# Four weight pieces issued behind the seventh expert's scatter-adds, and the final norm's chunk loads gated on the adds alone

## The chip, the cores and the metric

The kernel runs on one Trainium2 chip with 8 NeuronCores. Each core computes one of the eight sequences of the batch on its own; nothing is exchanged. The metric is the device time of the slowest core in microseconds (us). The engines of a core are TensorE (PE in the rows), VectorE (DVE), ScalarE (ACT), GpSimd (POOL) and SyncE (SP). GpSimd and SyncE also issue DMA transfers: those of GpSimd run on one queue (software, q0), those of SyncE on another (hardware, q1), and both are carried out by the same 16 DMA engines.

## The reference

For each sequence x [2048, 1024], in float32:

```python
x = layernorm(x + linear_attention(x, Wq, Wk, Wv, Wo))
# expert-choice FFN, 8 experts, each picks its 512 best rows of the 2048
Sm   = softmax(x @ Wg.T)                 # [2048, 8]
G, I = top_k(Sm.T, 512)                  # per expert: weights and row numbers
ex   = x[I]                              # [8, 512, 1024]
h1   = gelu(ex @ W1 + b1)                # W1 [8, 1024, 4096]
out  = G[..., None] * (h1 @ W2 + b2)     # W2 [8, 4096, 1024]
y    = zeros.at[I].add(out)
x = layernorm(x + y)
```

## The kernel before

**Stages.** The attention and the first norm come first; they write the normalized rows to a buffer `x1acc` in HBM (float32, [2048, 1024]) and a bf16 copy to `x1b`. Then the eight experts run one after the other, `e` = 0 to 7, and each adds its result rows into `x1acc`. At the end `x1acc` is normalized into `out`.

**Weights.** An expert's weights are 16 pieces: eight of W1, four for the first half of W2's columns, four for the second. A piece is 2 MB of float32 in HBM, cast to bf16 on the way, and loaded in two DMAs of 512 KB (as counted in bf16) by `wload(gi)`, lines L354 and L355. `gi` counts the pieces over all experts, so 112 to 119 are W1 of expert 7, 120 to 123 its first half of W2, 124 to 127 its second half. They go to the 13 slots of `ring`; piece `gi` waits until piece `gi - 13` has been used. GpSimd issues them in one loop over `gi`, and issues two other things inside it: the gather of the next expert's input rows (L377), and `adds(e)` (L389), four indirect DMAs that add the 512 result rows of expert `e`, which stand in `outsb`, into `x1acc`. `adds(e)` waits for the evictions of that expert (`s_ev`) and for the adds before (`s_add`). It stands ahead of piece 13 + 16 (e + 1), so `adds(6)` stands ahead of piece 125.

**TensorE.** Per expert 256 matmuls of W1 (L633, four groups of eight per piece), then 256 of W2 (L672). In expert 7 piece 121 is first used when the second quarter of the first W2 half begins.

**The end.** The rows that expert 7 picked are treated apart from the rest. After its last weight load GpSimd waits for all adds (`s_add`, 64 x 7), and gathers expert 7's 512 rows from `x1acc` into `outsb` in four indirect DMAs (L434, counted on `s_row`). VectorE waits for `s_row`, adds the bias rows (L1063, four instructions), then takes the statistics of chunks 0 to 7 of 128 rows each (L1051 to L1053, counted on `s_fv`), the four evictions of expert 7's first half (L1086), chunks 8 to 15, and the four evictions of the second half. A chunk is loaded from `x1acc` by SyncE (L333) into `fb[c]`: chunks 0 and 1 in the buffer of gathered rows, 2 to 15 in slots of `ring` that expert 7 no longer needs. ScalarE normalizes each chunk in five instructions (L1220 to L1232), GpSimd stores it to `out` (L439), and when all 16 stores are in, the 512 rows of expert 7, normalized by VectorE (L1094) with the factor from ScalarE (L1236, L1239), are scattered over them (L444).

**Order around the change.** Each engine runs its instructions in the written order and waits on semaphores. SyncE's chunk loads stand behind one wait for `s_row`; the load of chunk c from 4 on waits for the statistics of chunk c - 4, and every second one for the ring slot's last use.

Of the kernel before, what the change touches and what calls it, by code (L numbers as in the profile page):

```python
# [23 lines left out]
NCH = 16  # L24
RING = 13
NPC = 16
MAGIC = float(0x5F3759DF)

C_TRIU, C_TRIS, C_EG, C_IDB, C_IOTA, C_PC, C_IOA, C_RST, N_CB = (
# [5 lines left out]
def build_program():  # L35
# [23 lines left out]
    with ExitStack() as st_:  # L59
# [6 lines left out]
        def sem(name):  # L66
            return st_.enter_context(nc.semaphore(name))
# [151 lines left out]
        s_add = sem("s_add")  # L219
        s_row = sem("s_row")  # L220
# [81 lines left out]
        @block.sync  # L302
        def _(sync):
            sync.dma_start(out=xf[0], in_=x_d[0]).then_inc(s_x[0], 16)
            sync.dma_start(out=cb[:], in_=cb_d).then_inc(s_cb, 16)
            sync.dma_start(out=wg_f[:], in_=wg_d).then_inc(s_wg, 16)
            sync.dma_start(out=cf[:], in_=cf_d).then_inc(s_cf, 16)
            sync.dma_start(out=wo_f, in_=wo_d).then_inc(s_wo, 16)
            for g in range(1, NG):
                sync.dma_start(out=xf[g], in_=x_d[g]).then_inc(s_x[g], 16)  # L310
            sync.dma_start(out=b2f, in_=b2_d).then_inc(s_b2, 16)
            sync.dma_start(out=b1f[:], in_=b1_d).then_inc(s_b1, 16)
            sync.dma_start(out=ci[:], in_=ci_d).then_inc(s_ci, 16)
            sync.dma_start(out=sel[:], in_=sel_d).then_inc(s_sel, 16)
            for cc in range(NCH):
                sync.wait_ge(s_x1, cc + 1)
                sync.dma_start(out=x1acc[128 * cc:128 * (cc + 1), :],
                               in_=xs[cc]).then_inc(s_xs[cc], 16)
                sync.wait_ge(s_cv, cc + 1)
                sync.dma_start(out=x1b_d[128 * cc:128 * (cc + 1), :],  # L320
                               in_=xb[cc % 4]).then_inc(s_xb[cc % 4], 16)

            sync.wait_ge(s_row, 64)
            for c in range(NCH):
                if c >= 4:
                    sync.wait_ge(s_fv, c - 3)
                if c >= 2 and c % 2 == 0:
                    k = c // 2 + 2
                    if k < 8:
                        sync.wait_ge(s_h, 32 * 7 + 4 * (k + 1))  # L330
                    else:
                        sync.wait_ge(s_wp, 6 * 7 + k - 7)
                sync.dma_start(out=fb[c], in_=x1acc[128 * c:128 * (c + 1), :]  # L333
                               ).then_inc(s_fld[c], 16)

        @block.gpsimd
        def _(gpsimd):
# [4 lines left out]
            def wload(gi):  # L342
                e, k = divmod(gi, NPC)
                if gi >= RING:
                    e_, k_ = divmod(gi - RING, NPC)
                    if k_ < 8:
                        gpsimd.wait_ge(s_h, 32 * e_ + 4 * (k_ + 1))
                    elif k_ in (11, 15):
                        gpsimd.wait_ge(s_o, 8 * e_ + 4 * (k_ // 4 - 1))
                    else:  # L350
                        gpsimd.wait_ge(s_wp, 6 * e_ + 3 * (k_ // 12) + (k_ - 8) % 4 + 1)
                src = w1_d[e, k] if k < 8 else w2_d[e, (k - 8) // 4, (k - 8) % 4]
                dst = ring[:, gi % RING, :]
                gpsimd.dma_start(out=dst[:, 0:2048], in_=src[0]).then_inc(s_w[gi % RING], 16)  # L354
                gpsimd.dma_start(out=dst[:, 2048:4096], in_=src[1]).then_inc(s_w[gi % RING], 16)  # L355
# [14 lines left out]
            def gather(e):  # L370
                gpsimd.wait_ge(s_id, e + 1)
                if e == 0:
                    gpsimd.wait_ge(s_y, NCH)
                    for i in range(4):
                        gpsimd.wait_ge(s_xb[i], 64)
                for s in range(4):
                    gpsimd.indirect_dma_start(  # L377
                        xg[:, s, :], None, x1b_d, IOA(idx[:, e, s:s + 1], 0),
                    ).then_inc(s_gat[s], 16)

            def adds(e):
                if e == 0:
                    for i in range(NCH):
                        gpsimd.wait_ge(s_xs[i], 16)
                else:
                    gpsimd.wait_ge(s_add, 64 * e)
                gpsimd.wait_ge(s_ev, 8 * (e + 1))
                for s in range(4):
                    gpsimd.indirect_dma_start(  # L389
                        x1acc, IOA(idx[:, e, s:s + 1], 0), outsb[:, s, :], None,  # L390
                        compute_op=ALU.add).then_inc(s_add, 16)
# [30 lines left out]
            gather(0)  # L422
            for gi in range(RING, E * NPC):
                e, k = divmod(gi - RING, NPC)
                if k == 0 and e > 0:
                    adds(e - 1)
                wload(gi)
                if e == 0 and k == 10:
                    gather(1)
                if 0 < e < 7 and k == 3:  # L430
                    gather(e + 1)
# [18 lines left out]
        def _(tensor):  # L450
# [168 lines left out]
            for e in range(E):  # L619
                tensor.wait_ge(s_exa, 2 * e + 2)  # L620
                tensor.wait_ge(s_exd, 2 * e + 2)
                for kk in range(32):
                    gi = e * NPC + kk // 4
                    if kk % 4 == 0:
# [40 lines left out]
                for hh in range(2):  # L665
                    bank = w2bank(e, hh)

                    def w2mm(q, s, fl):
                        gi = e * NPC + 8 + 4 * hh + q
                        wt = ring[:, gi % RING, :].rearrange("p (f d) -> p f d", f=8)  # L670
                        for f in fl:
                            mm_ = tensor.matmul(  # L672
                                bank[s],
                                h1[:, 512 * (8 * q + f) + 128 * s:512 * (8 * q + f) + 128 * (s + 1)],
                                wt[:, f, :], start=(q == 0 and f == 0), stop=(q == 3 and f == 7))
                        return mm_
# [634 lines left out]
```

## Time and profile before

| what | value |
|---|---|
| time, median of 3 runs | 1139.51 us (1138.07 to 1146.65) |
| profiled execution | 1140.23 us |
| its span, slowest core (core 2) | 1137.2 us |
| spans of the 8 cores | 1136.9, 1132.3, 1137.2, 1128.1, 1129.1, 1134.3, 1131.6, 1134.8 us |
| TensorE busy | 1016.2 us, 89% of the span |
| VectorE, ScalarE, GpSimd busy | 236.4, 322.5, 260.6 us |
| mean granted TensorE clock | 0.940 on core 2 |
| bytes of GpSimd's queue, of SyncE's queue | 170.55 MB, 30.41 MB |
| shares of the chain that ended last | PE 74%, DMA 9%, DVE 8%, no visible wait 4% |

The span runs from the first to the last instruction of a core; the profiled execution's time has 3.0 us around it. The rows further down are from this one execution, and their times count from the start of the span. "Landing" of a DMA is the time from its issue until its semaphore has counted it. The busy share of the DMA engines is a mean over 16 and can read slightly over 1.

### The profile page before, as it was taken

The numbers are of one execution on the slowest core, as the hardware profiler recorded it, in microseconds if no ns is written. First come the engines' busy times: TensorE is split into PE (matmuls) and PEld (weight loads), VectorE is DVE, ScalarE is ACT, GpSimd is POOL, SyncE is SP. The second block draws the span as 40 slices with busy tenths as digits, with TensorE's granted clock in tenths as the row PEclk, the third lists the DMA queues.
The fourth block names the chain that finished last, engine by engine and source line by source line (L and its number), as shares of the span: only waits on it lengthen the run. The fifth ranks groups of instructions, "written<-read, shape, count | busy, mean of one in ns | idle before, by whom it ended". The sixth has DMA issues, their size and how long they took to land.

```text
span 1137.2 us, 13892 instructions; the slowest of 8 cores (1128.1 to 1137.2 us)
## 1 busy us (share of the span) xinstructions
PE 1016.2 (89%) x5049; PEld 478.5 (42%) x5140; DVE 236.4 (21%) x606; ACT 322.5 (28%) x531; POOL 260.6 (23%) x367
## 2 busy tenths in 40 slices
PE   3868816899999999999999999999999999999960
PEld 2424313344444444444444444444444444444420
DVE  2354363641200120012001200120012001100473
ACT  2333302330243024302430243024302430242272
POOL 2322211112142123212411231123112311211012
PEclk9878656999999999999999999999999999999985
DMA  9999873779999999999999999999999999999593
GB/s 268 195 207 223 216 142 74 133 132 160 169 163 187 174 169 161 184 172 173 164 183 173 172 163 180 174 173 163 179 177 174 158 180 178 167 164 184 186 363 144
DMA packets 55798, 201.84 MB, mean 177 GB/s; under 512 B 6564, under 2 KB 7076, under 8 KB 55220
## 3 DMA queue, kind: packets, MB, share of 16 engines
q0 software_dynamic: 47280, 170.55, 86.8%
q1 hardware_dynamic: 8452, 30.41, 7.7%
q8 instruction: 42, 0.69, 0.2%
q14 instruction: 24, 0.20, 0.1%
HBM read 298.05 MB, written 37.75 MB: 295 GB/s over the span
## 4 chain that ended last, share of the span: by engine, by line
PE 74%; DMA 9%; DVE 8%; issue 4%; ACT 1%; POOL 1%; DVEq 0%; SPq 0%; ACTq 0%; POOLq 0%
PE yA L633 32%; PE yB L672 17%; PE b L672 9%; PE yA L672 8%; DMA x1acc<-outsb,idx 4%; PE b L534 3%; DMA h<-x 2%; DVE cmp L1023 1%; DMA ring<-x1acc 1%; DMA outsb<-x1acc,idx 1%; PE b L569 1%; PE b L459 1%; PE b L468 1%; PE yA L519 0%; DVE outsb L1086 0%
## 5 line engine op out<-in xcount | busy, mean ns | idle before, releaser
L633 PE MATMUL yA<-exg,ring 128*128 128x512 bf16 x2001 | 447.5, 380 | 3.9 <-DVE exg L1005 1.4
L633 PEld LDWEIGHTS yA<-exg,ring 128*128 128x128 bf16 x2048 | 199.5, 98 | 241.1 <-issue 4.2
L1194 ACT ACTIVATE h<-yA,b1f 128x512 bf16<-128x512 f32 x256 | 175.9, 687 | 289.8 <-PE yA L633 281.5
L354 POOL DMA_DIRECT2D ring<-w x128 | 73.3, 572 | 624.9 <-PE yA L633 262.6
L672 PE MATMUL yB<-ring,h 128*128 128x512 bf16 x941 | 215.0, 379 | 1.0
L672 PEld LDWEIGHTS yB<-ring,h 128*128 128x128 bf16 x960 | 93.9, 98 | 113.0
L672 PE MATMUL b<-ring,h 128*128 128x512 bf16 x571 | 129.6, 379 | 0.3
L672 PE MATMUL yA<-ring,h 128*128 128x512 bf16 x495 | 113.7, 379 | 0.9
L1086 DVE SCALAR_TENSOR_TENSOR outsb<-yB,G,gb 128x512 f32<-128x512 f32 x28 | 21.0, 751 | 395.3 <-PE yB L672 381.3
L1214 ACT ACTIVATE gb<-b2bc,G 128x512 f32<-128x512 f32 x56 | 38.7, 716 | 171.0 <-DVE outsb L1086 171.0
L672 PEld LDWEIGHTS b<-ring,h 128*128 128x128 bf16 x576 | 56.4, 98 | 68.0
L355 POOL DMA_DIRECT2D ring<-w x128 | 74.0, 578 | 0.9 <-issue 0.9
L672 PEld LDWEIGHTS yA<-ring,h 128*128 128x128 bf16 x512 | 49.5, 98 | 57.1
L1184 ACT ACTIVATE exg<-b 128x1024 bf16<-128x1024 bf16 x16 | 16.4, 1024 | 192.1 <-PE b L569 161.1
L389 POOL DMA_INDIRECT x1acc<-outsb,idx x28 | 49.1, 1753 | 9.6 <-issue 7.8
L1005 DVE COPY exg<-b 128x1024 bf16<-128x1024 bf16 x16 | 11.1, 691 | 156.3 <-PE b L569 156.3
L377 POOL DMA_INDIRECT exg<-x1b,idx x32 | 31.3, 978 | 25.9 <-issue 25.9
L459 PE MATMUL b<-ring 128*128 128x512 bf16 x29 | 13.2, 632 | 22.3 <-ACT ring L1107 15.1
L368 POOL CAST ring<-h 128x1024 bf16<-128x1024 f32 x12 | 12.5, 1042 | 57.9 <-DVE h L820 57.9
L569 PE MATMUL b<-cbs,exg 128*128 128x128 bf16 x256 | 18.8, 230 | 6.8 <-DMA exg<-x1b,idx 6.5
L1023 DVE TENSOR_SCALAR_CACHE_REDUCE cmp<-smt,cand 128x128 bf16<-128x128 f32 x63 | 21.8, 346 | 8.2 <-DVE cmp L1023 0.5
L569 PEld LDWEIGHTS b<-cbs,exg 128*128 128x128 bf16 x256 | 16.8, 103 | 10.9 <-issue 7.6
(207 smaller groups left out, 509.4 us busy)
## 6 DMA issues: line engine op xcount, KB each, us to landing
ring<-w POOLq DMA_DIRECT2D x256, 512.0 KB, 24.3
ring<-x1acc SPq DMA_DIRECT2D x14, 512.0 KB, 8.2
out<-ring POOLq DMA_DIRECT2D x14, 512.0 KB, 7.6
x1acc<-h SPq DMA_DIRECT2D x12, 512.0 KB, 5.7
h<-x SPq DMA_DIRECT2D x2, 2048.0 KB, 15.7
x1b<-ring SPq DMA_DIRECT2D x16, 256.0 KB, 12.9
outsb<-x SPq DMA_DIRECT2D x1, 2048.0 KB, 26.2
exg<-x SPq DMA_DIRECT2D x1, 2048.0 KB, 32.2
```

Of the source, the lines that this page charges most:

```text
L354: gpsimd.dma_start(out=dst[:, 0:2048], in_=src[0]).then_inc(s_w[gi % RING], 16)
L355: gpsimd.dma_start(out=dst[:, 2048:4096], in_=src[1]).then_inc(s_w[gi % RING], 16)
L377: gpsimd.indirect_dma_start(xg[:, s, :], None, x1b_d, IOA(idx[:, e, s:s + 1], 0),).then_inc(s_gat[s], 16)
L389: gpsimd.indirect_dma_start(x1acc, IOA(idx[:, e, s:s + 1], 0), outsb[:, s, :], None, compute_op=ALU.add).then_inc(s_add, 16)
L459: mm = tensor.matmul(b4[:], wqk[:, j, :], xtb[g % 2][:, j, :], start=(j == 0), stop=(j == 7))
L534: tensor.matmul(b7[0:9, :], wgc[:, j, :], xf[g][:, j, :], start=(j == 0), stop=False)
L569: mm = tensor.transpose(bb[:, 128 * k:128 * (k + 1)], xg[:, s, 128 * k:128 * (k + 1)], IDB)
L633: mm = tensor.matmul(o, wt[:, k, 128 * (kk % 4):128 * (kk % 4 + 1)], exT[:, k, :], start=(k == 0), stop=(k == 7))
L672: mm_ = tensor.matmul(bank[s], h1[:, 512 * (8 * q + f) + 128 * s:512 * (8 * q + f) + 128 * (s + 1)], wt[:, f, :], start=(q == 0 and f == 0 ...
L1023: ins = vector.tensor_scalar(cmp3[:], smt[:], cfr[:, k:k + 1], None, ALU.is_ge, ALU.add, accum_out=cnt3[:, k:k + 1])
L1194: scalar.activation(h1[:, 512 * kk:512 * (kk + 1)], yA[:, 512 * (kk % 2):512 * (kk % 2) + 512], AF.Gelu_apprx_tanh, bias=b1f[:, kk, e:e + ...
L1214: scalar.activation(gb[:, i % 2, :], b2bc[:, 512 * hh:512 * (hh + 1)], AF.Copy, scale=G[:, e, s:s + 1]).then_inc(s_gb, 1)
```

## The change

Pieces 121 to 124 are no longer issued at their places in GpSimd's loop, but in one go right after `adds(6)` and ahead of piece 125. Each keeps its own wait for its ring slot. And SyncE's wait ahead of the chunk loads is for the adds of experts 0 to 6 (`s_add`) in place of the gathered rows (`s_row`), which are read from `x1acc` and don't change it. VectorE's wait for `s_row` stays.

```diff
+HOLD = (121, 122, 123, 124)
...
-            sync.wait_ge(s_row, 64)
+            sync.wait_ge(s_add, 64 * 7)
             for c in range(NCH):
                 if c >= 4:
                     sync.wait_ge(s_fv, c - 3)
...
                 e, k = divmod(gi - RING, NPC)
                 if k == 0 and e > 0:
                     adds(e - 1)
-                wload(gi)
+                    if e == 7:
+                        for gh in HOLD:
+                            wload(gh)
+                if gi not in HOLD:
+                    wload(gi)
```

GpSimd's instructions before, from piece 122 to the first half of piece 125; a piece is a pair of rows of L354 and L355, `s_wp` and `s_o` count uses by expert 6's W2 work, `s_h` groups of expert 7's W1 work:

```order
297 L354 DMA ring<-w 128x2048 [waits s_wp]
298 L355 DMA ring<-w 128x2048
299 L354 DMA ring<-w 128x2048 [waits s_wp]
300 L355 DMA ring<-w 128x2048
301 L354 DMA ring<-w 128x2048 [waits s_o]
302 L355 DMA ring<-w 128x2048
303 L389 DMA x1acc<-outsb,idx 2048x1024 [waits s_add,s_ev]
304 L389 DMA x1acc<-outsb,idx 2048x1024 x3
305 L354 DMA ring<-w 128x2048 [waits s_h]
```

And now, from the adds to the row gathers; every line number after the new constant is one to five higher:

```order
295 L390 DMA x1acc<-outsb,idx 2048x1024 [waits s_add,s_ev]
296 L390 DMA x1acc<-outsb,idx 2048x1024 x3
297 L355 DMA ring<-w 128x2048 [waits s_wp]
298 L356 DMA ring<-w 128x2048
...
303 L355 DMA ring<-w 128x2048 [waits s_o]
304 L356 DMA ring<-w 128x2048
305 L355 DMA ring<-w 128x2048 [waits s_h]
...
311 L439 DMA outsb<-x1acc,idx 128x1024 [waits s_add]
312 L439 DMA outsb<-x1acc,idx 128x1024 x3
```

The adds moved from row 303 to row 295, ahead of pieces 121 to 124 (rows 297 to 304); pieces 125 to 127 and the gathers stand where they stood. SyncE's instructions are the same in the same order; only the semaphore of one wait differs.

## Rows read from the trace of the kernel before

**Rows 1.** First line of the page, slowest core.

```profile
span 1137.2 us, 13892 instructions; the slowest of 8 cores (1128.1 to 1137.2 us)
```

**Rows 2.** Chain that ended last, core 2, its end: start us, us, step.

```profile
994.97 48.84 DMA x1acc<-outsb,idx
1048.41 15.11 DMA outsb<-x1acc,idx
1063.68 4.88 DVE outsb L1063 x4
```

**Rows 3.** Timeline of GpSimd on core 2, start us, us, instruction.

```profile
987.91 0.53 POOL L354 DMA_DIRECT2D ring<-w  x1 [6.74 <-PE yB L672]
...
989.27 1.65 POOL L389 DMA_INDIRECT x1acc<-outsb,idx  x1 [0.30 <-issue]
...
995.95 1.19 POOL L354 DMA_DIRECT2D ring<-w  x1
...
1008.85 0.54 POOL L354 DMA_DIRECT2D ring<-w  x1 [5.82 <-PE yA L633]
```

**Rows 4.** Chain that ended last on core 5, its last adds and gathers.

```profile
995.03 43.87 DMA x1acc<-outsb,idx
1043.40 17.72 DMA outsb<-x1acc,idx
```

**Rows 5.** Second halves of pieces 121, 124, 127, core 5, each with its landing.

```profile
L355 POOL DMA_DIRECT2D ring<-w x1: 547/547/547, 966.1 to 966.1; - x1
...
DMA to landing us min/median/max: 38.3/38.3/38.3
...
L355 POOL DMA_DIRECT2D ring<-w x1: 535/535/535, 988.6 to 988.6; - x1
...
DMA to landing us min/median/max: 39.6/39.6/39.6
...
L355 POOL DMA_DIRECT2D ring<-w x1: 547/547/547, 1009.6 to 1009.6; - x1
...
DMA to landing us min/median/max: 46.5/46.5/46.5
```

**Rows 6.** DMA issues by line on the page: count, size, median us to landing.

```profile
ring<-w POOLq DMA_DIRECT2D x256, 512.0 KB, 24.3
ring<-x1acc SPq DMA_DIRECT2D x14, 512.0 KB, 8.2
```

**Rows 7.** Stretches of core 2; last three columns: TensorE clock, DMA share, GB/s.

```profile
955.00:985.00 30.00, 29.84 (x161) 14.57 (x163) 4.82 (x7) 4.77 (x7) 4.23 (x8) 1.00 1.04 172
1010.00:1035.00 25.00, 24.84 (x115) 11.31 (x116) 0.00 (x0) 10.58 (x16) 0.00 (x0) 1.00 1.04 158
1055.00:1063.00 8.00, 7.95 (x38) 3.64 (x38) 0.00 (x0) 0.00 (x0) 0.00 (x0) 1.00 0.14 49
1090.00:1110.00 20.00, 8.32 (x39) 3.58 (x37) 14.15 (x27) 15.59 (x37) 4.11 (x8) 0.82 0.98 363
```

**Rows 8.** Timeline of the tail of core 2, several engines; in brackets idle before.

```profile
1049.81 3.62 PE L672 MATMUL yB<-ring,h 128*128 128x512 bf16 x16
...
1068.72 0.69 DVE L1051 BATCH_NORM_STATS2 fst<-exg 128x6 f32<-128x512 f32 x1 [0.17 <-DVE outsb L1063]
...
1071.90 0.29 ACT L1220 ACTIVATE frs<-fmv,cfs 128x1 f32<-128x1 f32 x1
...
1079.20 0.69 DVE L1051 BATCH_NORM_STATS2 fst<-ring 128x6 f32<-128x512 f32 x1 [1.48 <-DMA ring<-x1acc]
...
1091.25 7.07 PE L672 MATMUL b<-ring,h 128*128 128x512 bf16 x32
...
1093.72 0.29 ACT L1220 ACTIVATE frs<-fmv,cfs 128x1 f32<-128x1 f32 x1 [1.47 <-DVE fmv L1053]
...
1113.96 0.28 ACT L1236 ACTIVATE rrs<-rmvv,cfs 128x1 f32<-128x1 f32 x1
...
1126.70 0.96 POOL L444 DMA_INDIRECT out<-outsb,idx  x1 [2.41 <-DVE outsb L1094]
```

## The prediction

> **What bounds the kernel now.** I read the page first, then the chain that ended last, then the engines around that chain's last steps. The page says 1137.2 us for the slowest core [rows 1]. TensorE is busy nearly throughout, but the end of the chain shows another thing: on core 2 it runs through the scatter-adds of expert 6 (48.84 us from the last issue to landing), the four row gathers of expert 7 (15.11 us) and then VectorE's row work at 1063.68 [rows 2]. TensorE is done at 1091.25 + 7.07 = 1098.3 [rows 8], 38.9 us before the span ends. So the last 74 us hang on one event, the landing of the row gathers, which I call the gate: 1063.6 on core 2, 1043.40 + 17.72 = 1061.1 on core 5 [rows 2, 4]. Whatever moves the gate moves the end one for one, until TensorE binds.
>
> What sets the gate is the DMA traffic that GpSimd issues. The DMA engines are busy to a share of 1.04 both from 955 to 985 and from 1010 to 1035 [rows 7], so transfers wait in line. The adds are issued at 989.27, behind piece 124 (987.91), and pieces 125 to 127 follow them between 995.95 and 1008.85 [rows 3]. Core 5 has the landings. Both halves of a piece count on one semaphore, so only the second half's landing means that the piece is in. The second half of 121 lands at 966.14 + 38.3 = 1004.4, of 124 at 988.6 + 39.6 = 1028.2, the fourth add at 995.03 + 43.87 = 1038.9, the second half of 127 at 1009.6 + 46.5 = 1056.1 and the fourth gather at 1061.1 [rows 4, 5]. Transfers leave in the order of issue, and the gathers, issued up to 1043.40, land only 5.0 us after a piece issued before them. It is one line, not several. On core 2 only 0.14 of the DMA engines' time is busy from 1055 to 1063 [rows 7], about 2 of 16: a few engines lag behind the others, and those have no gap until the gate.
>
> **The change part by part.** *The hold.* Pieces 121 to 124 were issued as their slots came free, up to 987.91; now they come after the adds. The adds wait for the evictions of expert 6, so they start at most about 1 us earlier than 989.27. What changes is what stands ahead of them: on the lagging engine of core 5, four pieces fewer. A piece costs 1.05 MB at the 172 GB/s of pure weight traffic [rows 7], 6.1 us; from 122 to 124, three pieces with some adds traffic on the other engines took 23.8 us. From 121's landing to the gate are 1061.1 - 1004.4 = 56.7 us, in which six pieces (36.6), the gathers (5.0) and hence the adds (15.1) passed. In the new order 120 lands at about 1004.4 - 6.1 = 998.3, the adds at 998.3 + 15.1 = 1013.4 instead of 1038.9 (on core 2 some 5 us later), then seven pieces (42.7), then the gathers (5.0): 1061.1. The same gate. The line is only re-sorted: GpSimd issues the gathers after piece 127, as before, and the adds were not what the gathers waited behind, the weights were. The adds are 25 us earlier and the gathers stay in line instead of waiting at the engine.
>
> Does the hold leave a hole in the line? On the lagging engine 120 is under way until 998, and the first add is there at 989: none. On the fast engines, 120, issued some 7 us before 121, that is at 959, is done after the 24.3 us of a median weight half [rows 6], at 983 at the earliest: a hole of up to 6 us, on engines that the gate does not wait for. The adds take GpSimd about 7 us (989.27 to 995.95), the held pieces are there from about 997, with 2 x 0.57 us of issue each; 4 x 1.15 = 4.6 us push piece 125 to about 1001 and 126 to 1002, and 127 waits for TensorE at 1008.85 as now. The adds themselves take longer than their issue, so no second hole opens. I put the hold at 0. For TensorE, 121 is wanted at 1049.81 [rows 8] and lands at about 1020 to 1026: 24 us spare; the later ones are wanted 6.9 us apart and land 6.1 us apart, so none is late.
>
> *The chunk loads.* SyncE waited for the gate and now waits for the adds. It runs ahead only with chunks 0 to 3: chunk 4 asks for the first statistic, which VectorE makes after the gate and the row work. Chunks 2 and 3 also ask for 16 groups of expert 7, done at about 1015. So 4 x 0.524 MB enter the DMA engines between 1013 and 1020, ahead of the gathers. Their price is not in this trace at that place. By bytes: in the tail, at a busy share of 0.98, the engines move 363 GB/s [rows 7], 1.44 us a chunk, 5.8 us for four. The bound below is 0, if they fill gaps. The bound above is their landing time: 8.2 us at the median among other traffic [rows 6], two pairs, 16.4 us. I take 5.8, because the lagging engines have no gap to hide them in: the gate goes from 1063.6 to 1069.4.
>
> What the row shows of such loads is that they land in 8.2 us where a weight half needs 24.3 [rows 6], so they overtake. The Trainium skill, "DMA: Bandwidth & Descriptors", section "Queues, rings and completion order", says that each DMA engine takes turns between the queue rows it has work for, packet by packet. By that rule the loads pass and the weights lose just those bytes, 5.8 us; by their landing times it would be 16.4 us and the time 1154. This rule speaks against the second edit.
>
> *What they give back.* VectorE waited 1.48 us for chunk 4, and this and smaller waits made it late after its four evictions, so that ScalarE sat idle 1.47 us before chunk 8 [rows 8]. With four chunks in place the DMA engines carry 12 loads instead of 16 beside the 16 stores of the tail. ScalarE takes 2.49 us a chunk without idling; 16 of them are 39.9 us, and it used 1113.96 - 1071.90 = 42.06 [rows 8]. At best 2.1 us come back; bounds 0 and 2.1, and I take 2.1, since VectorE would then have its eighth statistic 0.3 us ahead of ScalarE. The first two chunks give nothing: VectorE begins their statistics at 1068.72 without a DMA wait, just behind its row work. After ScalarE's last chunk the end is fixed: 1137.2 - 1113.96 = 23.2 us, with the last scatter issued at 1126.70 [rows 8].
>
> *The sum.* The profiled execution took 1140.23 us for its span of 1137.2. 1140.23 + 5.8 - 2.1 = 1143.9. It stands 0.72 above the median of 1139.51, so the forecast is 1143 us. Within this case 1139 to 1148: the price between half and all of it plus a small hole, the return between 0 and 2.1.
>
> **The rivals.** *The loads are free.* If the lagging engines are not those that the chunk loads meet, or have slack, the gate stays and only the return is left: 1139.5 - 2.1 = 1137 us. For it: from 1045 on the engines are only partly busy. Against: the loads go out at 1013 to 1020, inside the saturated stretch, and a lagging engine pays whenever the bytes come.
>
> *The gathers get out early* (faster). If the new order lets gathers issued at about 1014 to 1019 land 15.11 us after issue, as they did on core 2 [rows 2], the gate is at about 1034, and TensorE binds: 1098.3 + 3.4 for the last row's eviction and scaling + 10.5 after its scatter's issue (1137.2 - 1126.70) = 1112.2, so 1115 us. It needs gathers that pass seven pieces of weights. Against it stands every landing of core 5, but the adds on core 5 may also be cheaper when they don't meet the weights on other engines: a part of the 15.1 us. A partial form, the gate 5 us earlier, gives about 1133.
>
> *The loads cost their landing* (slower). Four loads at 16.4 us, less 2.1: 1154 us. It decides where the delay passes 13.5 us. For it: adds and weights on the lagging engines already cost more than bytes say (23.8 us for three pieces instead of 18.3). Against: in the tail loads and stores together reach full rate.
>
> *A held piece late* (slower). It starts where 121 lands after 1049.81, 24 us later than I work out, and then TensorE has 25 us of room before its end binds (1137.2 - 1112.2). Practically excluded.
>
> **How the numbers follow.** My forecast 0.50; loads free 0.23; gathers early 0.15, a part of it in the partial form; loads at landing cost 0.10; a late piece 0.02. About 1% (11.4 us) is what a measurement of this kernel can tell from no change. Faster by more: 0.13; slower by more: 0.11; within: 0.76. The range of 8 in 10 takes in the forecast, the free loads and the partial early gate, and the lower half of the costly loads: 1131 to 1150.
>
> **What would show it.** The adds landing at 1009 to 1019 on all cores and GpSimd's gathers issued right behind; the gathers landing 45 to 55 us after their issue instead of 15 to 20; SyncE's first four loads at 1009 to 1020; VectorE's row work at 1066 to 1070 on the slowest core; then no idle time of ScalarE before chunk 8. A row work before 1055 would say that the line is not one line, and the forecast falls; after 1076, that the loads cost far more than their bytes. TensorE waiting for weights in expert 7 would say that the hold is not covered.

## Result: 0.37% slower, and the profile after

| | kernel before | changed kernel |
|---|---|---|
| median | 1139.48 us (22 runs) | 1143.13 us (22 runs) |
| ratio | 1 | 1.0037, 95% interval 1.0026 to 1.0047 |
| spans of the cores | 1128.1 to 1137.2 us | 1133.4 to 1140.1 us |
| gate, mean of 8 cores (slowest) | 1058.9 (1063.7) us | 1062.8 (1065.2) us |
| tail, gate to end of span, mean | 74.1 us | 74.8 us |

The gate is the start of VectorE's four bias additions, which follow the landing of the row gathers at once. The medians are over all 22 runs, while the ratios, here and below, leave out the few executions of either kernel in which the cores of one half of the chip ran slower at a lower clock. The change is slower by about 4 us: the gate came 3.9 us later in the mean of the cores, the tail behind it did not shrink. The first line of the page of the changed kernel, slowest core (core 7), against [rows 1]:

```profile
span 1140.1 us, 13983 instructions; the slowest of 8 cores (1133.4 to 1140.1 us)
```

The chain that ended last, on core 4 (start us, us, step), against [rows 2]. The gathers now stand in line for 48.60 us instead of 15.11, and the adds are gone from the chain:

```profile
1014.61 48.60 DMA outsb<-x1acc,idx
1063.38 4.88 DVE outsb L1068 x4
```

GpSimd's timeline on core 2, against [rows 3]. The adds start at 987.46, the five pieces 121 to 125 follow from 994.14 on, about 1.1 us apart, 127 comes at 1007.23, and the gathers at 1009.86, where the kernel before issued them at 1044.57:

```profile
987.46 1.65 POOL L390 DMA_INDIRECT x1acc<-outsb,idx  x1 [29.52 <-DVE outsb L1091]
...
994.14 1.18 POOL L355 DMA_DIRECT2D ring<-w  x1
...
998.43 1.17 POOL L355 DMA_DIRECT2D ring<-w  x1
...
1007.23 0.54 POOL L355 DMA_DIRECT2D ring<-w  x1 [5.83 <-PE yA L638]
...
1009.86 1.01 POOL L439 DMA_INDIRECT outsb<-x1acc,idx  x1 [1.58 <-DMA x1acc<-outsb,idx]
```

On core 5, against [rows 4, 5]: second halves of pieces 120 and 127, and between them, under L390, the fourth of the adds, each with its landing. 120 is in at 988.1 and the adds at 991.5 + 10.5 = 1002.0; 127 is in at 1006.2 + 48.6 = 1054.8, and the fourth gather landed at 1061.8, the same order in one line:

```profile
L356 POOL DMA_DIRECT2D ring<-w x1: 547/547/547, 955.9 to 955.9; - x1
...
DMA to landing us min/median/max: 32.2/32.2/32.2
```

```profile
L390 POOL DMA_INDIRECT x1acc<-outsb,idx x1: 1547/1547/1547, 991.5 to 991.5; - x1
...
DMA to landing us min/median/max: 10.5/10.5/10.5
```

```profile
L356 POOL DMA_DIRECT2D ring<-w x1: 547/547/547, 1006.2 to 1006.2; - x1
...
DMA to landing us min/median/max: 48.6/48.6/48.6
```

Stretches of core 2 (last three columns: TensorE clock, DMA share, GB/s), against [rows 7]. Two idle stretches are new. From 980 to 990 the share is 0.63, the hole of the hold, where the kernel before has 1.04; from 1065 to 1070, just behind the gate at 1064.65, it is 0.01. The low share just ahead of the gate is not new, as [rows 7] show:

```profile
980.00:990.00 10.00, 10.00 (x48) 4.58 (x47) 3.00 (x4) 3.55 (x6) 2.24 (x2) 1.00 0.63 104
...
1060.00:1070.00 10.00, 10.00 (x48) 4.51 (x47) 5.18 (x5) 0.00 (x0) 0.00 (x0) 1.00 0.05 20
1065.00:1070.00 5.00, 5.00 (x25) 2.25 (x24) 4.83 (x5) 0.00 (x0) 0.00 (x0) 1.00 0.01 3
```

In the kernel before, with its gate at 1063.68, the first four chunk loads fill that stretch:

```profile
1065.00:1070.00 5.00, 4.95 (x24) 2.27 (x24) 4.72 (x5) 0.00 (x0) 0.00 (x0) 1.00 0.97 369
```

SyncE's chunk loads on core 7, the slowest. Two go out at 1009.80, two from 1015.22, 50 us before the gate; the merged row then runs on to the last of them:

```profile
1009.80 0.86 SPq L334 DMA_DIRECT2D exg<-x1acc  x2
1015.22 87.36 SPq L334 DMA_DIRECT2D ring<-x1acc  x14
```

The tail of core 7 (in brackets idle before, and what ended it). VectorE waits for chunk 6 (2.08 us) and chunk 7 (1.59 us), and ScalarE stands idle 3.19 us ahead of chunk 8; on the same core of the kernel before it was 2.18:

```profile
1073.37 0.30 ACT L1225 ACTIVATE frs<-fmv,cfs 128x1 f32<-128x1 f32 x1
...
1083.04 0.69 DVE L1056 BATCH_NORM_STATS2 fst<-ring 128x6 f32<-128x512 f32 x1 [2.08 <-DMA ring<-x1acc]
...
1086.44 0.69 DVE L1056 BATCH_NORM_STATS2 fst<-ring 128x6 f32<-128x512 f32 x1 [1.59 <-DMA ring<-x1acc]
...
1090.95 7.07 PE L677 MATMUL b<-ring,h 128*128 128x512 bf16 x32
...
1096.99 0.30 ACT L1225 ACTIVATE frs<-fmv,cfs 128x1 f32<-128x1 f32 x1 [3.19 <-DVE fmv L1058]
...
1117.04 0.28 ACT L1241 ACTIVATE rrs<-rmvv,cfs 128x1 f32<-128x1 f32 x1
```

Core 7 is not typical. Over the eight cores ScalarE's idle time ahead of chunk 8 went from 1.9 us in the mean to 1.3, but on cores 0, 1, 4 and 5 a gap of 1.5 to 2.4 us opened ahead of chunk 12, for which VectorE waited 4.6 to 5.4 us there. From the start of the first chunk to the end of the 16th ScalarE took 43.5 us in the mean, 42.8 before. Core 1 of the changed kernel:

```profile
1104.17 0.69 DVE L1056 BATCH_NORM_STATS2 fst<-ring 128x6 f32<-128x512 f32 x1 [5.42 <-DMA ring<-x1acc]
```

```profile
1106.07 0.29 ACT L1225 ACTIVATE frs<-fmv,cfs 128x1 f32<-128x1 f32 x1 [2.43 <-DVE fmv L1058]
```

### The profile page after: what moved, and what is told of

It reads as the page before. It is cut to its first block, busy times and chain, and to the rows that moved or that the text cites. A ratio compares the mean times of both kernels' runs of the same rounds, so it can differ in the third digit from the quotient of the medians.

```text
span 1140.1 us, 13983 instructions; the slowest of 8 cores (1133.4 to 1140.1 us)
## 1 busy us (share of the span) xinstructions
PE 1020.4 (89%) x5140; PEld 476.6 (42%) x5140; DVE 236.3 (21%) x606; ACT 323.3 (28%) x531; POOL 261.2 (23%) x367
## 4 chain that ended last, share of the span: by engine, by line
PE 75%; DVE 7%; another core or an unknown queue 7%; issue 4%; DMA 3%; ACT 2%; DVEq 0%; POOL 0%; SPq 0%; ACTq 0%; POOLq 0%
PE yA L638 32%; PE yB L677 17%; PE yA L677 8%; PE b L677 8%; PE b L539 3%; DMA h<-x 2%; DVE cmp L1028 1%; PE b L574 1%; PE b L464 1%; DMA ring<-x1acc 1%; PE b L473 1%; DVE outsb L1091 1%; PE yA L524 0%; PE yB L524 0%
## 5 line engine op out<-in xcount | busy, mean ns | idle before, releaser
L355 POOL DMA_DIRECT2D ring<-w x128 | 75.6, 593 | 597.5 <-PE yA L638 265.3
L356 POOL DMA_DIRECT2D ring<-w x128 | 77.0, 605 | 0.9 <-issue 0.9
L1189 ACT ACTIVATE exg<-b 128x1024 bf16<-128x1024 bf16 x16 | 16.4, 1025 | 192.3 <-PE b L574 192.3
L390 POOL DMA_INDIRECT x1acc<-outsb,idx x28 | 49.3, 1759 | 37.9 <-DVE outsb L1091 29.5
```

What stands on the lines that cost most here:

```text
L390: gpsimd.indirect_dma_start(x1acc, IOA(idx[:, e, s:s + 1], 0), outsb[:, s, :], None, compute_op=ALU.add).then_inc(s_add, 16)
```

## The experiments

Ten kernels, each with its ratio to the kernel before, measured beside it on the same chip. The groups ran on different chips, on which the kernel before had medians of 1138.61 to 1143.62 us, so small steps between rows of different groups are less sure than each row's own ratio. Gate and tail are from one profile each, means over the 8 cores; gates of the cores of one run lie 5 to 17 us apart, so differences of a mean of 1 or 2 us are not told from nothing.

| kernel | ratio (95% interval) | gate | tail |
|---|---|---|---|
| before | 1 | 1058.9 | 74.1 |
| changed | 1.0037 (1.0026 to 1.0047) | 1062.8 | 74.8 |
| hold alone | 0.9987 (0.9960 to 1.0015) | 1056.9 | 74.2 |
| early loads alone | 1.0040 (1.0016 to 1.0064) | 1065.6 | 73.9 |
| hold, two early loads | 1.0008 (0.9985 to 1.0030) | 1061.3 | 73.8 |
| changed, loads 4 to 15 at the gate | 1.0004 (0.9979 to 1.0030) | 1064.9 | 71.5 |
| before, loads unpaced | 0.9994 (0.9974 to 1.0014) | 1058.3 | 72.5 |
| gathers behind 122 | 0.9945 (0.9923 to 0.9967) | 1027.7 | 97.9 |
| the same, unpaced | 0.9969 (0.9945 to 0.9993) | 1026.2 | 97.6 |
| gathers behind 121, unpaced | 0.9914 (0.9891 to 0.9936) | 1019.6 | 100.9 |
| gathers behind 121, paced | 0.9924 (0.9911 to 0.9938) | 1023.2 | 100.8 |
| gathers behind the adds | 0.9948 (0.9934 to 0.9961) | 1021.4 | 106.2 |

### Which of the two edits costs

The hold alone:

```diff
-            sync.wait_ge(s_add, 64 * 7)
+            sync.wait_ge(s_row, 64)
```

> The hold alone: pieces 121 to 124 behind the adds, SyncE's chunk loads still wait for the gathered rows. In the changed kernel's profile the DMA engines' busy share fell to 0.77 and 0.48 between 980 and 990 us, a hole of about 3.8 us of work. Theory A (bytes in line; the hold costs nothing because a lagging engine has no hole): ratio to the kernel before 1.000, gate (start of VectorE's row work) where it was, 1053 to 1064 us. Theory B (the hole counts, since the engines lag by different amounts and a small lag leaves none to absorb it): cores whose engines lag least get a gate 2 to 5 us later, ratio 1.001 to 1.003. If B, the cost of the loads is the rest of the measured 1.0037.

Measured 0.9987, an interval that holds 1. The mean gate is 2.0 us earlier than before, not later. The hole is there (DMA share 0.64 to 0.98 from 980 to 990 over the cores, 1.02 to 1.06 before), and the gathers land 44 us after their issue on the slowest core:

```profile
1016.76 43.99 DMA outsb<-x1acc,idx
1060.92 4.89 DVE outsb L1068 x4
```

Theory A stands: the hole of the hold costs no time that can be measured; its interval does not exclude a cost of up to 0.15%, the low end of what Theory B gave. Even a share of 0.64 in 10 us, 3.6 us of engine time lost on core 3, went with a gate of 1055.3, the second earliest of that run. The early loads alone, in the kernel before:

```diff
-            sync.wait_ge(s_row, 64)
+            sync.wait_ge(s_add, 64 * 7)
```

> The wait alone: SyncE's chunk loads wait for the adds, no piece is held. The adds land at 1029 to 1044 us, so the first four loads go out then, still ahead of the gathers in line. Theory A (the loads cost their bytes on a saturated line): gate 3 to 6 us later than before, ratio 1.003 to 1.005. Theory B (the loads meet engines that are partly idle by then and only the hole of the hold costs): gate moves by under 2 us, ratio 0.999 to 1.002. In both the idle stretch of the DMA engines right after the gate appears, and the tail behind the gate isn't shorter.

Measured 1.0040, the whole cost of the change. The mean gate is 6.7 us later than before. On core 5, the slowest, SyncE's loads start at 1040.38, and the last gather, issued at 1044.81, lands 24.80 us later, not 17.72 [rows 4]:

```profile
1040.38 1.00 SPq L333 DMA_DIRECT2D exg<-x1acc  x2
1041.47 65.01 SPq L333 DMA_DIRECT2D ring<-x1acc  x14
```

```profile
1044.81 24.80 DMA outsb<-x1acc,idx
```

The idle stretch behind the gate is there as well, with a DMA share of 0.00 from 1070 to 1076. With half of the early loads, in the changed kernel:

```diff
             for c in range(NCH):
+                if c == 2:
+                    sync.wait_ge(s_row, 64)
```

> The changed kernel with chunks 2 and 3 waiting for the gathered rows, so that two loads instead of four go ahead of the gathers. Theory A (1.44 us of line per load): gate 2.9 us earlier than in the changed kernel, and since the early loads give nothing back behind the gate, ratio to the kernel before 1.001 to 1.002 where the changed kernel has 1.0037. Theory B (the hole makes the cost): 1.003 to 1.004 as the changed kernel.

Measured 1.0008. Between the hold alone and the changed kernel it lies where half of the loads should put it: steps of 0.21% (2.4 us) and 0.29% (3.3 us) for two loads each, 1.2 to 1.7 us of time a load. The mean gate, 1061.3, is 1.5 us ahead of the changed kernel's, where Theory A had 2.9. The intervals overlap, that of this run reaches Theory B's 1.003, and so the halves are not proved equal; the order is that of Theory A.

### Why nothing came back behind the gate

```diff
-                if c >= 4:
-                    sync.wait_ge(s_fv, c - 3)
+                if c == 4:
+                    sync.wait_ge(s_row, 64)
```

> The changed kernel with chunks 4 to 15 loaded from the gate on without waiting for the statistics of chunk c - 4; the first of them waits for the gathered rows instead. In the changed kernel the DMA engines stand idle from the gate to about 7 us behind it (busy share 0.01 to 0.09 from 1060 to 1070 us on core 2), because the load of chunk 4 waits for the first statistic. Theory A (that idle stretch is why the early loads gave nothing back): VectorE's waits for chunks 4 to 15 go, ScalarE runs its 16 chunks without a gap, the tail behind the gate is 2 to 3.5 us shorter than the changed kernel's 73 to 76 us, ratio to the kernel before 1.000 to 1.002. Theory B (stores and loads share one limit, and loading sooner delays the stores as much): tail as long as before, 1.0037.

The tail is 71.5 us on seven cores and 71.4 on the eighth, where the changed kernel has 73.1 to 76.5; ratio 1.0004. Its interval just touches that of the changed kernel, but the step of 0.33% agrees with the 3.3 us by which the mean tail is shorter. On core 3, the slowest, the gate is at 1068.17 and ScalarE has its 16 chunks done in 1116.60 - 1076.39 = 40.21 us, 2.5 us a chunk; on core 7 of the changed kernel it took 43.67:

```profile
1068.17 4.87 DVE L1068 SCALAR_TENSOR_TENSOR outsb<-b2bc,G,outsb 128x1024 f32<-128x1024 f32 x4 [78.76 <-DMA outsb<-x1acc,idx]
```

```profile
1076.39 0.29 ACT L1225 ACTIVATE frs<-fmv,cfs 128x1 f32<-128x1 f32 x1
...
1116.60 0.28 ACT L1241 ACTIVATE rrs<-rmvv,cfs 128x1 f32<-128x1 f32 x1
```

No core has a gap of ScalarE. So the give-back exists, 2.6 us against the kernel before where 2.1 was forecast, but only when the engines are given work in the idle stretch, and the four early loads cost the gate more than it brings. Can the kernel before have it for nothing, with every load issued at the gate?

```diff
-                if c >= 4:
-                    sync.wait_ge(s_fv, c - 3)
```

> The kernel before with one edit: chunks 4 to 15 are loaded without waiting for the statistics of chunk c - 4, all from the gate on (the wait for the gathered rows stays first). Theory A (the pacing leaves the DMA engines idle just behind the gate and makes VectorE late; with it gone the tail is ScalarE's 16 chunks without a gap): tail 71.5 us on every core instead of 73.0 to 75.5, gate as before, ratio 0.997 to 0.998. Theory B (only early loads let the tail shrink): tail still 73 to 75, ratio 1.000.

Half. Tails are 71.5 to 71.9 on five cores, 73.5 to 74.5 on cores 0, 3 and 4, whose gates are among the latest, and the ratio 0.9994 doesn't differ from 1. On core 3 the first loads share the engines with the later ones, chunk 6 is late by 1.13 us, and ScalarE idles 2.66 us:

```profile
1082.50 0.69 DVE L1049 BATCH_NORM_STATS2 fst<-ring 128x6 f32<-128x512 f32 x1 [1.13 <-DMA ring<-x1acc]
```

```profile
1095.73 0.30 ACT L1218 ACTIVATE frs<-fmv,cfs 128x1 f32<-128x1 f32 x1 [2.66 <-DVE fmv L1051]
```

Theory A holds on five cores; the pace of the loads was not the only reason for the gaps. In the run before, four chunks were in place when the rest was asked for, and no core had a gap.

### Moving the gate

If one line sets the gate, the gathers must be issued ahead of the weights, not behind them. The gathers go into a function `rows()` with their wait for `s_add`, called inside the hold, with `ROWS_AFTER = 122`; SyncE waits for `s_row`:

```diff
                         for gh in HOLD:
                             wload(gh)
+                            if gh == ROWS_AFTER:
+                                rows()
...
-            gpsimd.wait_ge(s_add, 64 * 7)
-            for s in range(4):
-                gpsimd.indirect_dma_start(
-                    outsb[:, s, :], None, x1acc, IOA(idx[:, 7, s:s + 1], 0),
-                ).then_inc(s_row, 16)
```

> The row gathers of expert 7 are taken out of their place behind piece 127 and issued behind the adds and pieces 121 and 122; 123 to 127 follow them. SyncE's loads wait for the gathered rows, paced as before. Theory A (the gate is set by what stands ahead of the gathers in one line): the adds land at 1003 to 1012, the gathers behind 12 us of weights and their own 5 us, gate at 1020 to 1030 instead of 1053 to 1064; then TensorE binds, done at 1098 as before, span 1112 to 1120, ratio 0.978 to 0.986. Theory B (the gathers wait for something else, such as the adds' own landing or GpSimd's issue): gate above 1045, ratio above 0.99. A held piece that lands late would show as TensorE idle in expert 7.

The gate is at 1024 to 1033 us, 31 us earlier, as Theory A has it. The time gained is 0.55%, not the 1.4 to 2.2% expected, for the tail grew from 74.1 to 97.9: the end no longer follows the gate one for one. TensorE's end is not the last thing either: it ends at 1098 as before, and the span is 1129.7. From 1020 to 1080 the DMA engines of core 7 are full, because weights, chunk loads and stores now share the same stretch:

```profile
1020.00:1040.00 20.00, 20.00 (x94) 9.11 (x93) 4.87 (x4) 8.10 (x12) 4.11 (x8) 1.00 1.02 217
1040.00:1060.00 20.00, 20.00 (x95) 9.04 (x93) 6.39 (x12) 10.96 (x24) 1.61 (x3) 1.00 1.04 231
1060.00:1080.00 20.00, 20.00 (x94) 9.05 (x93) 8.21 (x15) 9.21 (x21) 2.13 (x4) 1.00 1.02 329
```

Three variants. Without the pacing:

```diff
-                if c >= 4:
-                    sync.wait_ge(s_fv, c - 3)
```

> As the run with the gathers behind piece 122, and chunks 4 to 15 without the wait for statistics. If the tail is bound by TensorE's end by then, the pacing is worth nothing: ratio within 0.2% of that run. If the store of the last chunk binds (ScalarE's 16 chunks end after TensorE's last group), it is 1 to 3 us faster. If the loads push the weights too far back, TensorE waits for pieces 125 to 127 and it is slower.

0.9969, no gain; the intervals of the two touch. With one piece ahead of the gathers, `ROWS_AFTER = 121`, first unpaced, then paced:

> As the run before this one, but with one piece instead of two ahead of the gathers. By Theory A (one line) the gate is another 6 us earlier unless the line runs empty before the adds have landed, since GpSimd waits for the adds before it issues anything else; then a hole of up to 6 us opens and piece 127 is later. Time within 0.3% of the run with two pieces if TensorE's end binds both.

0.9914, with the gate at 1015.9 to 1022.6. Earlier by 6.6 us, as expected, and also faster by more than the 0.3% allowed: TensorE's end is not what binds. The rows of core 7, the slowest, show what does. VectorE waits for one chunk load after the other, up to chunk 15; only then, 1.1 us behind TensorE's end at 1095.4, does it come to the four rows of the second half, which stand behind the chunks in its order. They take it until 1111.6, and the last scatter goes out at 1112.70:

```profile
1094.76 0.69 DVE L1059 BATCH_NORM_STATS2 fst<-ring 128x6 f32<-128x512 f32 x1 [0.35 <-DMA ring<-x1acc]
...
1096.47 0.72 DVE L1094 SCALAR_TENSOR_TENSOR outsb<-yA,G,outsb 128x512 f32<-128x512 f32 x1
```

```profile
1112.70 0.96 POOL L452 DMA_INDIRECT out<-outsb,idx  x1 [0.27 <-issue]
```

> Gathers behind the adds and piece 121, chunk loads paced by the statistics as in the kernel before. Between the two runs with the gathers behind 122 the paced one was faster (0.9945 against 0.9969), so unpaced loads crowd the weights and each other. Theory A (all that the engines carry from the adds on is one sum, and the end follows it): gate 1016 to 1023 as unpaced, ratio 0.988 to 0.991. Theory B (the gate still sets the end): nothing more than the 0.9914 of the unpaced run.

0.9924, the same as unpaced within the intervals, with gates at 1018.7 to 1031.5, some later than expected. Neither theory is borne out over the other by it. What pacing is worth here is not settled: on core 2, the slowest, TensorE waited for a weight piece, so that a held piece was late in this run:

```profile
PE yA L682 <- DMA ring<-w: 6.7, 1, 6.7
```

This and the run before it have the lowest ratios of the study, below both kernels. And with no piece at all in between:

```diff
+                        rows()
                         for gh in HOLD:
                             wload(gh)
```

> The same with no piece between the adds and the gathers. GpSimd waits for the adds to land with nothing behind them in the line. Theory A (sum of DMA work plus holes): gate 1012 to 1017, but a hole of 3 to 6 us on all engines around 1005 to 1012, piece 121 at about 1022, still before 1049: ratio 0.988 to 0.994, not better than with one piece. Theory B (gate sets the end): 4 to 6 us faster than with one piece.

0.9948, slower than with one piece (the interval touches that of the paced run) and just outside what Theory A gave. The gate is not earlier by a whole piece (1012.3 to 1028.8), since on some cores the adds themselves landed late, and the line runs dry. Stretches of core 1, the slowest, DMA share 0.57 and 0.15:

```profile
1000.00:1010.00 10.00, 10.00 (x48) 4.47 (x46) 0.00 (x0) 4.53 (x7) 0.00 (x0) 1.00 0.57 88
1010.00:1020.00 10.00, 10.00 (x48) 4.57 (x47) 0.00 (x0) 4.03 (x8) 2.32 (x3) 1.00 0.15 20
```

That is 13 us of engine time lost, more than the 3 to 6 expected, and a held piece is late on four cores, by 6.6 to 10.3 us. Among the waits of core 1:

```profile
PE yA L680 <- DMA ring<-w: 10.3, 1, 10.3
```

Theory B, the gate alone, falls here: the tail grew from 100.8 to 106.2 us in the mean, and core 5, where no piece was late, had its gate at 1012.3 and ended at 1117.4, against 1019.1 and 1118.4 in the run before. Why one piece ahead of the gathers does better than two stays open: the DMA share from 980 to 1020 is 0.82 to 1.03 over the cores of the two runs with one, 0.89 to 0.98 with two, so the holes don't tell them apart. No run does.

## Why the prediction was right, and where it missed

**The bound.** Right. The end followed the gate on all eight cores, 73.0 to 76.5 us behind it in both kernels, though TensorE was done at 1098.0 in the changed one.

**The line.** Right. The gathers landed 46.7 to 51.0 us after their issue on all eight cores, inside the stated 45 to 55, and issuing them 28 us earlier in the mean (1008.7 instead of 1036.8) moved the gate nowhere. The rival in which they get out early fell. Its mechanism, an earlier gate, was right all the same when the order in the line was changed: 1019.6 to 1027.7. Its price was not: it took TensorE's end as the next bound and counted 3.4 us behind it for the last row alone. In the run with one piece ahead, VectorE was kept at the chunk loads until TensorE was done, and then had all four rows before it, 15.1 us.

**The hold at 0.** Right by the run with the hold alone. The hole was 3.7 us on core 2 of the changed kernel, 4.0 at most on any core, within the bound of 6 us. But the adds landed earlier than the stated 1009 to 1019: at 1002.0 on core 5 and by 1010.8 on every core, since GpSimd issued the gathers then. I had carried the lag of [rows 5] over to the new run, with 120 in at 998.3. In the kernel before it was indeed in at 959.2 + 39.3 = 998.5, in the changed one at 988.1. The lag isn't a property of the core.

**The loads at 5.8 us.** Right in size. From the hold alone to the changed kernel the mean gate moved 1062.8 - 1056.9 = 5.9 us; from before to the early loads alone 6.7, and the ratio alone, 1.0040, shows the cost. The bound by landing times, 16.4, is excluded, and so is the rival of free loads. The Trainium skill, "DMA: Bandwidth & Descriptors", section "Queues, rings and completion order", has each DMA engine take turns between the queues; by that rule the weights lose the bytes of the loads, and these runs agree, with 1.5 and 1.7 us of gate a load beside 1.44 by bytes. The run with two early loads splits the 5.9 us unevenly, 2.2 us a load for the first two and 0.75 for the others, which is within what one profile of each can tell.

**The return at 2.1 us.** This step failed. It said that with four chunks in place ScalarE would lose its gap before chunk 8, since 12 loads compete with the stores instead of 16. The tail did not get shorter: 0.7 us longer in the mean in the changed kernel, 0.2 shorter with the early loads alone, neither told from nothing, where 2.1 were to come back. On seven of the eight cores the gap before chunk 8 stayed, 0.55 to 3.19 us, and on four another opened before chunk 12.

Two things were wrong in it. The wait of 1.48 us in [rows 8] was read as the one for chunk 4. On core 2 VectorE starts its chunks at 1068.72, 1070.44, 1072.13, 1074.18 and 1075.91, so the one at 1079.20 is chunk 5, and chunk 4 began without a wait:

```profile
1075.91 0.69 DVE L1051 BATCH_NORM_STATS2 fst<-ring 128x6 f32<-128x512 f32 x1
```

In the kernel before, no core waited more than 0.2 us for one of the chunks 0 to 4, but for 0.81 us on core 7 for chunk 1; the waits were for chunks 5 to 7 and 12 to 15. The early loads brought what nobody was short of. And I missed when the other loads start: chunk 4 is tied to the first statistic, which is done 7 us behind the gate. By then the loads of chunks 0 to 3 were through in the kernel before as well, so taking them away emptied the stretch behind the gate (share 0.97 before, 0.01 now on core 2) and relieved none of the loads behind them. I had written down the tie myself, for the question of how many loads run ahead, and not used it for the give-back. With the tie cut the tail was 71.5 us, 2.6 us shorter than before in the mean and 2.0 on core 2, for which the sum had 2.1. Without any early load, cutting it alone gave the same tail on the five best cores, so the return came from the tie and not from the early loads.

**The total.** 1143 forecast, 1143.13 measured. The terms were 0, +5.8 and -2.1; measured on the gates and tails they are -2.0 (not told from 0), +5.9 and +0.7. The sum is so close because the missed return was made up for by the small gain of the hold and by the slowest core: its gate moved only 1.5 us, from 1063.7 to 1065.2, just ahead of the 1066 to 1070 that the prediction named as its sign. The profiled execution itself took 1141.67 us, the shortest of the 22, so its rows stand for the lower end. The close figure is partly luck. What holds of it is the sign and the rough size, and these rest on the loads.

## What to carry to other kernels

In a saturated line of DMA transfers an early issue buys nothing: what lands first is what stands first, so move the transfer that others wait for ahead of those with slack, and keep just enough behind its wait that the line doesn't run dry. Data prefetched into such a line delays whatever is critical behind it, here by about its bytes, and it is paid back only if it is data that was waited for, or if the engines are given work in the time that it frees; count which transfer each wait is for, and look for the wait that starts the next one. Before taking a gain from moving a gate, add up everything that will then share the engines, and what stands behind it in the order of each engine.

## What the runs showed of the hardware

A few of a core's 16 DMA engines lag behind the others. In the run with the hold alone, just ahead of the gate of core 0, the share is 0.12, about 2 of 16 engines at work, as in [rows 7]:

```profile
1055.00:1061.00 6.00, 5.95 (x29) 2.73 (x28) 0.08 (x1) 0.00 (x0) 0.00 (x0) 1.00 0.12 47
```

The mean alone could also be many engines at work now and then. The starts and durations of the single packets in the trace of the kernel before say otherwise: on core 2 three packets are in flight for nearly all of 1054 to 1058, two for nearly all of 1058 to 1060, then two or one until 1062, as when single engines with a backlog finish one after the other.

How far they lag changes from one execution to the next: on core 5 the second half of piece 120, which stands behind the same transfers in both kernels, landed 39.3 us after its issue in the kernel before and 32.2 in the changed one, and on core 7 it was the other way round, 37.2 and 38.3. The Trainium skill, "DMA: Bandwidth & Descriptors", section "Latency and other measured facts", calls two engines of the sixteen usually slower under GpSimd's queue; a few packets in flight fit that, and no row here shows which engines they are.

The scatter-adds took about 16 us for 2 MB: on core 5 of the changed kernel the first was issued at 985.95, when little stood in the line, and the last landed at 1002.0, 10.5 us after its issue. So the 43.87 us of [rows 4] were mostly time in the line.
